# Macaron block on eight cores: score matmuls in head pairs on two 64-row halves, two copies of the query and key stacks

## The chip, the cores and the metric

One Trainium2 chip, all 8 cores, one program. Each core takes one of the four sequences and half of its 128-token query tiles. The time is device microseconds of the slowest core; a repeat of this kernel agrees within some 0.2%.

## What is computed

Three layers over `x` of 4 x 1024 tokens x 128 features, fp32: a causal FFN block (attention of 16 heads of 8, then four experts), a plain attention (ALiBi, 4 key heads, not causal), and the FFN block once more.

```python
x = x + 0.5 * _L0_ffn_ref(_layernorm(x), ...)
x = x + _L0_attn_ref(_layernorm(x), Wq, Wk, Wv, Wo)
x = x + 0.5 * _L0_ffn_ref(_layernorm(x), ...)
# _L0_ffn_ref:
q, k = _rms(heads(wq), qn_w), _rms(heads(wk), kn_w)            # 16 heads of 8
attn = softmax(where(causal, q @ k.T * HD ** -0.5, -inf))
x = x + (attn @ v) @ wo.T                                      # features 0..31 of the sum are 0
xf = _rms(x, n2_w); wts = top-2 of softmax(xf @ gate_w.T), normalized
o0 = gelu(xf @ e0_up.T) @ e0_down.T
o1 = silu(xf @ e1_w1.T) * (xf @ e1_w2.T) @ e1_down.T
o2 = gelu(gelu(gelu(xf @ e2_l1.T) @ e2_l2.T) @ e2_l3.T) @ e2_l4.T
o3 = gelu(gelu(xf @ e3_down.T) @ e3_up.T) @ e3_out.T
return x + sum of wts[e] * o_e                                 # features 0..31 of the sum are 0
# _L0_attn_ref: softmax(q @ k.T * scale + slope * (key - query)) @ v @ Wo
```

## The kernel before, in words

**Layers and units.** Both cores of a sequence compute the first two layers (l = 0, 1) for all 8 tiles, the last (l = 2) for their own 4. A layer's attention is cut into units `(a0, na, k0, nk, part)` of `UNITS`: `na` query tiles against `nk` key tiles, for each of 4 groups `g` of 4 heads. Layer 1's first four query tiles meet keys 0 to 3 and 4 to 7 in two parts.

**One unit.** The softmax is taken in two passes. A step `max` (L767) multiplies a query tile of one head with up to 512 keys into one PSUM bank; VectorE takes the negated maximum over the bank (L1062). In FFN layers a second matmul (L770) adds the causal mask. `split` (GpSimd, L1338) cuts the maxima into three bf16 parts, `turn` transposes them and a DMA writes them as extra rows of the query stack (L1454). Then `score` (L790) multiplies keys with queries, transposed, with the maximum already taken off by these rows; ScalarE takes the exponential into SBUF (L941). `values` (L810) multiplies four heads' exponentials with V in four groups of 32 columns, in fp32, and sums over key tiles in one of two PSUM banks kept for it; ScalarE copies the sums out (`evac`, L949), PE transposes them (`out`, L745) and VectorE divides (L1118).

**The stacks.** The operands of `max` and `score` are bf16. `p_split` cuts q and k into three bf16 parts in fp32 precision; `p_store` (L1424) writes them to DRAM, 12 DMAs for a chunk of tiles, and `stack` (L1442) reads them back as 48 rows per head (8 features x 6 products of parts), with 16 more rows for maxima, ALiBi and masks. `QS` holds two heads on rows 0 to 63 and 64 to 127. `KZ` is kept twice, each copy with one half of the rows zeroed (L1048), so a matmul over all 128 rows yields one head. There is one `QS` and one `KZ`: the stack step of layer l waits for the last score of layer l - 1.

**Experts.** For each chunk of two own tiles PE multiplies up (`m_up`, L913), VectorE copies each 256-column result to `HID` (L1270), and ScalarE takes GELU of several results at once in place (`m_gelu`, L1026), in three levels. `e1g` and `e1u` give the gated expert (L1020, L1259, L1264). `m_down` (L922) multiplies down.

**Order.** `all_steps()` lists each step's parts by engine with a cost, `plan()` runs a list scheduler with priorities `URGENCY` and returns the order of every engine's queue, the same on all cores; the other matmuls use 6 ring banks, of which the planner gives one to each step. Every engine, and SP with its DMAs, goes through its list in order.

Of the kernel before, what the change touches and what calls it, by code (L numbers as in the profile page):

```python
# [107 lines left out]
ROWS_HEADS = np.array([4 * g + 2 * q + e for e in range(2) for g in range(G) for q in range(2)])  # L108
# [32 lines left out]
RING = 6  # L141
# [28 lines left out]
def heads_at_once(n):  # L170

    return min(4, BANK // (n * P))


def score_steps(l, u, g, kt):

    n = next(p[2] for p in pieces(l, u) if p[0] == kt)
    many = heads_at_once(n)
    many = many if 4 % many == 0 else 1
    return [("score", l, u, g, kt, j, many) for j in range(0, 4, many)]  # L180


def last_scores(l, u, g):
    return score_steps(l, u, g, pieces(l, u)[-1][0])

# [16 lines left out]
def max_steps(l, u, g):  # L202
    a0, na, k0, nk, _ = UNITS[l][u]
    out = []
    for j in range(4):
        for a in range(a0, a0 + na):
            end = (k0 + nk) * P if not is_ffn(l) else (position(l, a) // 2 + 1) * 2 * P
            for lo in range(k0 * P, end, BANK):
                out.append(("max", l, u, g, j, a, lo, min(lo + BANK, end)))
    return out  # L210


def two_banks(l, u):

    return any(s[6] >= BANK and s[6] != UNITS[l][u][2] * P for s in max_steps(l, u, 0))
# [21 lines left out]
def made(l, c, w):  # L237
# [5 lines left out]
UPS1 = [("e0u", 0), ("e0u", 1), ("e2a", 0), ("e2a", 1), ("e3a", 0)]  # L243
UPSG = [("e1g", 0), ("e1u", 0), ("e1g", 1), ("e1u", 1)]
UPS2 = [("e3b", 0), ("e3b", 1), ("e2b", 0), ("e2b", 1)]
UPS3 = [("e2c", 0), ("e2c", 1)]
UPS = UPS1 + UPSG + UPS2 + UPS3
LEVEL_UPS = (UPS1, UPS2, UPS3)

LOADS = ["x0", "vectors", "w_early"] + [f"x{c}" for c in range(1, len(PREP[0]))] + ["heads", "keys0", "keys1", "rows0",  # L250
         "rows1", "w_late"]

URGENCY = {'m_up': 5.2,
           'm_ao': 19.6,
           'm_down': 16.8,
           'm_gate': 82.8,
           'ones': -24.8,
           'p_split': -3.2,
           'p_store': -3.2,
           'm_square': -6.3,  # L260
           'm_rexp': 17.8,
           'values': -24.9,
           'evac': 16.8,
           'm_u': 6.8,
           'p_sum': 16.0,
           'm_route': -4.5,
           'max': -2.2,
           'p_stats': -0.6,
           'score': 0.3,
           'm_out': 9.0,  # L270
           'p_qk': 3.5,
           'm_gelu': -3.5,
           'split': -5.8,
           'turn': 6.0,
           'stack': -1.2,
           'p_norm': 7.9,
           'zero': -21.2,
           'p_spread': -4.9,
           'p_root': -22.0,
           'out': 7.7,  # L280
           'm_norm': 22.1,
           'p_turn': 15.8,
           'm_x': 19.4,
           'm_yturn': 3.7,
           'load': 13.0,
           'p_square': 6.1,
           'm_logits': -0.2,
           'm_rms': -2.9}


TABLE = {"score": "exp", "m_rexp": "exp", "rescale": "exp", "m_up": "exp", "m_gelu": "gelu", "p_root": "sqrt"}
TABLE_US = 1.28
RELUCTANCE = 3.0
DMA_US = 2.2
LANDING = {("load", "x0"): 5.0, ("load", "x1"): 5.0, ("load", "x2"): 9.0, ("load", "w_early"): 7.0, ("load", "heads"): 7.0,
           ("load", "keys0"): 11.0, ("load", "keys1"): 11.0, ("load", "rows0"): 11.0, ("load", "rows1"): 11.0,
           ("load", "w_late"): 17.0, ("p_store",): 2.4, ("stack",): 4.0}
ISSUE_US = 0.6
SIGNAL = 0.2
RING_KINDS = ("max", "score", "turn", "out", "p_turn", "p_qk", "p_v", "p_sum", "p_spread", "m_aturn", "m_ao", "m_out",  # L300
              "m_yturn", "m_gate", "m_up", "m_down")
# [8 lines left out]
def all_steps():  # L310
# [6 lines left out]
    def ups(l, c, of):  # L317
        return [("m_up", l, c) + u for u in of]

# [5 lines left out]
    for e in range(2):  # L325
        step(("zero", e), ("v", 4.3, []))
# [6 lines left out]
    for i, (l, u, g) in enumerate(SEQ):  # L333
# [3 lines left out]
        maxed = [("v", s) for s in maxes]  # L337
        for s in maxes:
            _, _, _, _, j, a, lo, hi = s
            n = hi - lo  # L340
            ps = {("d", ("stack", l, c)) for c in chunks_over(l, (position(l, a), 1)) + chunks_over(l, (lo // P, n // P))}
            ps = sorted(ps) + [("v", ("zero", e)) for e in range(2)] + [("d", ("load", f"{k}{e}")) for e in range(2) for k in ("keys", "rows")]
            if part == 1:
                ps.append(("d", ("turn", l, u - 1, g)))
            tail = is_ffn(l) and hi == (position(l, a) // 2 + 1) * 2 * P
            step(s, ("t", 0.015 + n / 2400 + 0.07 * tail, ps),
                 ("v", 0.07 + n / 960, [("g", ("split",) + two)] if two else []))
# [1169 lines left out]
```

## Time and profile before

| | |
|---|---|
| median of 3 runs | 656.52 us (655.84 to 656.86) |
| profiled execution, span of the slowest core | 655.1 us (cores 650.4 to 655.1) |
| PE / PE weight loads busy | 569.1 / 308.5 us |
| DVE / ACT / POOL busy | 460.8 / 387.3 / 139.6 us |
| TensorE clock granted, mean of each core | 0.928 to 0.942 |

The profiled execution has no time of its own beside its span; the runs' median lies 1.4 us above the span, which is what lies around it. Busy time is the union of an engine's instructions: a matmul's record includes its way through the array, so records overlap, and PE busy all the time is not PE streaming all the time.

### The profile page before, as it was taken

The page shows a single profiled execution, that of the slowest core. Times are in us where ns is not written, and L with a number is a line of the kernel's source. Part 1 is how long each engine was busy: PE and PEld are TensorE (multiplying, and loading weights), DVE is VectorE, ACT ScalarE, POOL GpSimd, SP SyncE. Part 2 cuts the span into 40 slices and gives each one's busy share as a digit, 9 for nine tenths or more (in the row PEclk, how much of TensorE's full clock was granted, in tenths as well). Part 3 has the DMA queues.
Part 4 walks back from the last instruction along what each step waited for, and adds up shares of the span by engine and source line. Part 5 has one row for each costly group of instructions (what it writes and reads, how often), then busy time and mean ns, then how long its engine had stood idle before and what let it go on. Part 6 is the DMA issues. An engine that isn't in the chain of part 4 may idle for free.

```text
span 655.1 us, 12310 instructions; the slowest of 8 cores (650.4 to 655.1 us)
## 1 busy us (share of the span) xinstructions
PE 569.1 (87%) x4616; PEld 308.5 (47%) x4616; DVE 460.8 (70%) x1124; ACT 387.3 (59%) x717; POOL 139.6 (21%) x375
## 2 busy tenths in 40 slices
PE   1659869999999986879999999999998389999865
PEld 1535435665555554643332334444553245666544
DVE  7219949978886724798889989998831298685352
ACT  1424636687488592406876587667888055859521
POOL 3425413212122313112101000103041134221100
PEclk9668979999999997898999999999999599999976
DMA  8365620000000229322300000000032912200000
GB/s 159 118 101 103 118 31 3 3 3 2 3 1 2 51 31 141 74 30 49 50 2 2 3 2 1 3 3 2 2 71 32 125 27 39 39 3 2 11 0 9
DMA packets 37908, 23.72 MB, mean 36 GB/s; under 512 B 6760, under 2 KB 36696, under 8 KB 37720
## 3 DMA queue, kind: packets, MB, share of 16 engines
q1 hardware_dynamic: 37848, 22.92, 20.2%
q8 instruction: 37, 0.61, 0.4%
q14 instruction: 23, 0.19, 0.1%
HBM read 13.58 MB, written 8.91 MB: 34 GB/s over the span
## 4 chain that ended last, share of the span: by engine, by line
PE 68%; DVE 17%; DMA 4%; ACT 4%; POOL 3%; issue 2%; SPq 2%; POOLq 0%; DVEq 0%; ACTq 0%
PE PS L810 18%; PE PS L790 17%; PE PS L767 12%; DVE NM L1062 10%; PE PS L913 8%; PE PS L745 3%; PE PS L922 3%; DMA QS<-CTS 2%; DMA QS<-scratch_parts 2%; PE PS L833 2%; PE PS L770 1%; DVE KZ L1048 1%; DVE WS L1280 1%; PE PS L853 1%; SPq L1424 1%
## 5 line engine op out<-in xcount | busy, mean ns | idle before, releaser
L1062 DVE TENSOR_REDUCE NM<-PS 128x1 f32<-128x512 f32 (+1 forms) x544 | 313.1, 632 | 45.4 <-PE PS L770 28.8
L941 ACT ACTIVATE EXPS<-PS 128x512 f32<-128x512 f32 x496 | 267.9, 604 | 101.8 <-PE PS L790 98.9
L790 PE MATMUL PS<-QS,KZ 128*128 128x256 bf16 (+2 forms) x992 | 190.9, 276 | 11.1 <-DMA QS<-CTS 8.2
L767 PE MATMUL PS<-KZ,QS 128*128 128x512 bf16 (+1 forms) x544 | 181.6, 371 | 16.5 <-DMA QS<-scratch_parts 11.0
L810 PE MATMUL PS<-EXPS,V 128*32 128x256 f32 (+2 forms) x1984 | 156.2, 393 | 0.1
L790 PEld LDWEIGHTS PS<-QS,KZ 128*128 128x128 bf16 x992 | 77.6, 98 | 114.7 <-DVE NM L1062 29.3
L767 PEld LDWEIGHTS PS<-KZ,QS 128*128 128x128 bf16 x544 | 52.9, 100 | 71.0 <-DVE NM L1062 25.8
L913 PE MATMUL PS<-HID,W 128*128 128x256 f32 x228 | 64.0, 424 | 8.9 <-ACT HID L1026 4.8
L810 PEld LDWEIGHTS PS<-EXPS,V 128*32 128x32 f32 x1984 | 41.1, 109 | 53.7 <-issue 46.2
L1338 POOL CAST CT<-NM 128x8 bf16<-128x8 f32 (+2 forms) x44 | 8.4, 192 | 216.7 <-DVE NM L1073 117.1
L913 PEld LDWEIGHTS PS<-HID,W 128*128 128x128 f32 x228 | 44.5, 208 | 21.5 <-issue 4.9
L1324 POOL TENSOR_SCALAR_AFFINE_SELECT EXPS<-EXPS 128x512 f32<-128x512 f32 x48 | 30.6, 639 | 100.3 <-ACT EXPS L941 98.0
L1270 DVE COPY HID<-PS 128x256 f32<-128x256 f32 x66 | 26.8, 421 | 28.3 <-PE PS L913 28.0
L770 PE MATMUL PS<-negmask,identb 128*128 128x128 bf16 x192 | 42.4, 228 | 0.0
L931 ACT ACTIVATE hT<-PS 128x256 f32<-128x256 f32 (+1 forms) x10 | 4.2, 425 | 46.2 <-PE PS L745 46.1
L949 ACT ACTIVATE OT<-PS 128x256 f32<-128x256 f32 (+2 forms) x44 | 17.8, 404 | 21.5 <-PE PS L810 16.8
L1376 POOL TENSOR_TENSOR SQ<-QK,PARTS 128x256 f32<-128x256 f32 (+2 forms) x20 | 14.6, 744 | 59.0 <-ACT PARTS L995 58.9
L1026 ACT ACTIVATE HID<-HID 128x1280 f32<-128x1280 f32 (+2 forms) x18 | 17.7, 986 | 15.2 <-DVE HID L1270 15.1
L922 PE MATMUL PS<-W,HID 128*128 128x96 f32 x192 | 25.1, 292 | 1.5 <-ACT HID L1026 1.3
L922 PEld LDWEIGHTS PS<-W,HID 128*128 128x128 f32 x192 | 23.9, 206 | 4.1 <-DVE HID L1270 2.0
L1117 DVE RECIPROCAL RD<-PS 128x8 f32<-128x8 f32 (+1 forms) x36 | 7.0, 195 | 22.9 <-PE PS L745 22.6
L770 PEld LDWEIGHTS PS<-negmask,identb 128*128 128x128 bf16 x192 | 19.8, 103 | 1.3
(116 smaller groups left out, 478.9 us busy)
## 6 DMA issues: line engine op xcount, KB each, us to landing
KZ<-scratch_parts SPq DMA_DIRECT2D x16, 192.0 KB, 4.6
scratch_parts<-PARTS SPq DMA_DIRECT2D x30, 96.0 KB, 2.3
QS<-scratch_parts SPq DMA_DIRECT2D x14, 192.0 KB, 5.9
scratch_parts<-PARTS SPq DMA_DIRECT2D x36, 64.0 KB, 2.1
W<-weights SPq DMA_DIRECT2D x1, 2050.0 KB, 14.4
QS<-query_rows SPq DMA_DIRECT2D x6, 256.0 KB, 9.0
KZ<-scratch_parts SPq DMA_DIRECT2D x4, 384.0 KB, 8.6
scratch_parts<-PARTS SPq DMA_DIRECT2D x6, 192.0 KB, 3.0
```

The lines of the kernel that those rows point to most:

```text
L745: last = pe.transpose(to[:, t * P:(t + 1) * P], source(t), ident[:, :])
L767: last = pe.matmul(to[:, 0:hi - lo], QS[:, h // 2, a * P:(a + 1) * P], KZ[:, h % 2, h // 2, lo:hi], start=True, stop=not tail)
L770: last = pe.matmul(to[:, at - lo:at - lo + P], identb[:, :], negmask[:, :], start=False, stop=True)
L790: last = pe.matmul(to[:, k * n * P:(k + 1) * n * P], KZ[:, h % 2, h // 2, kt * P:(kt + 1) * P], QS[:, h // 2, lo * P:(lo + n) * P], start= ...
L810: last = pe.matmul(to[32 * j:32 * j + 32, (lo - a0) * P:na * P], V[:, l % 2, kt, VW * h:VW * h + 32], exps(l, u, g, kt)[:, j, :], start=(k ...
L913: last = pe.matmul(to, wcol(name, at, at + P), rows, start=(i == 0), stop=(i == len(src) - 1))
L922: last = pe.matmul(to[:, e * OUTW:(e + 1) * OUTW], hidden[:, k, t * P:(t + 1) * P], wcol(f"d{e}", k * D + KEEP0, (k + 1) * D), start=(k == ...
L941: act.activation(exps(l, u, g, kt)[:, j:j + many, :], ring_bank(s, many * n).rearrange("p (j n) -> p j n", j=many), ACT.Exp).then_inc(sm[" ...
L949: act.activation(OT[:, i % 2, 0:UNITS[l][u][1] * P], sums_bank(l, u, g), ACT.Copy).then_inc(sm["s_evac"], 1)
L1062: dve.tensor_reduce(NM[:, i % 2, (lo - k0 * P) // BANK, a - a0, j:j + 1], ring_bank(s, hi - lo), AXX, ALU.max, negate=True).then_inc(sm["v ...
L1270: dve.tensor_copy(m.RAW[name][:, k, 0:n], ring_bank(s, n)).then_inc(sm["v_work"], 1)
L1324: pool.affine_select(out=square, in_=square, compare_op=ALU.is_ge, fill=0.0, base=0, pattern=[[0, 4], [1, P]], channel_multiplier=-1).then ...
```

## The change

**Halves.** `max` and `score` are steps of a pair of heads. Each head's matmul reads only its own 64 rows of `QS` and of the one key stack `KS` (no zeroed copy); the two matmuls of a pair stand side by side on the two row halves of the array and write two neighbouring banks. The mask is added in four 64-row matmuls. One VectorE or ScalarE instruction reads both banks (`both_banks`), so 1024 columns where it was 512. By the instruction lists there are 248 maxima (544 before) and 280 exponentials (496; 64 of the new ones have 512 columns). The matmuls of `max` and `score` stay 544 and 992, each on 64 rows; mask matmuls go from 192 to 384.

**Stacks twice.** `QS` and `KS` are held twice, by the layer's parity; `stack` of layers 0 and 1 waits for no score, that of layer 2 for layer 0's last. The constant rows of both copies are loaded at the start (8 DMAs instead of 4), those of layer 2 with `rows2`.

**Ten DMAs a chunk.** 6 stores of 128 partitions (12 of 64) and 4 stack reads; a store leaves when its own part is cut, and q and k have semaphores of their own.

**GELU from PSUM.** One `m_up` is both 128-column halves, in one bank; ScalarE reads the bank with GELU and writes `HID`. The 66 copies L1270 are gone; GELUs are 36 (18 before). The two gated-expert operations read 512 columns at a time.

**One sums bank.** `values` has one bank instead of two; the ring has 7, three neighbouring pairs and one single.

**Planner.** Costs and `URGENCY` are new, and a small cost stands on a change between ways of cutting the array.

```diff
-ROWS = [(4 * g + 2 * q + e, d) for e in range(2) for d in range(HD) for g in range(G) for q in range(2)]
+ROWS = [(2 * m + e, d) for d in range(HD) for e in range(2) for m in range(H // 2)]
...
-RING = 6
+SUMS = 1
+RING = 8 - SUMS
+TAKEN_TOGETHER = {"max": True, "score": True}
...
+def score_steps(l, u, g, kt):
+    n = piece(l, u, kt)[2]
+    return [("score", l, u, g, kt, qs) for qs in (((0, 1),) if 2 * n * P <= BANK else ((0,), (1,)))]
...
-UPS1 = [("e0u", 0), ("e0u", 1), ("e2a", 0), ("e2a", 1), ("e3a", 0)]
+FROM_Y = ["e0u", "e2a", "e3a", "e1g", "e1u"]
+FROM_HIDDEN = {"e3b": "e3a", "e2b": "e2a", "e2c": "e2b"}
+STORES = {0: [(0, 3, 0), (3, 2, 2), (5, 1, 3)], 1: [(5, 1, 0), (3, 2, 2), (0, 3, 3)]}
...
-        QS = sb("QS", [P, H // 2, S], BF16)
-        KZ = sb("KZ", [P, 2, H // 2, S], BF16)
+        QS = sb("QS", [P, 2, H // 2, S], BF16)
+        KS = sb("KS", [P, 2, H // 2, S], BF16)
...
-                        last = pe.matmul(to[:, 0:hi - lo], QS[:, h // 2, a * P:(a + 1) * P], KZ[:, h % 2, h // 2, lo:hi],
-                                         start=True, stop=not tail)
-                        if tail:
-                            last = pe.matmul(to[:, at - lo:at - lo + P], identb[:, :], negmask[:, :], start=False, stop=True)
+                        for i, q in enumerate(qs):
+                            to = [ring_bank(s, BANK, e)[:, i * n:(i + 1) * n] for e in range(2)]
+                            for e in range(2):
+                                at = slice(HROWS * e, HROWS * (e + 1))
+                                last = pe.matmul(to[e], QS[at, par, 2 * g + q, a * P:(a + 1) * P], KS[at, par, 2 * g + q, lo:hi],
+                                                 start=True, stop=not tail)
+                            for e in range(2 * tail):
+                                at = slice(HROWS * e, HROWS * (e + 1))
+                                pe.matmul(to[e][:, own:own + P], identb[at, :], negmask[at, :], start=False, stop=False)
+                            for e in range(2 * tail):
+                                at = slice(HROWS * e, HROWS * (e + 1))
+                                last = pe.matmul(to[e][:, own:own + P], swapped[at, :], maskswap[at, :], start=False, stop=True)
...
+                                last = pe.matmul(ring_bank(s, BANK, e)[:, i * n * P:(i + 1) * n * P],
+                                                 KS[at, par, 2 * g + q, kt * P:(kt + 1) * P],
+                                                 QS[at, par, 2 * g + q, lo * P:(lo + n) * P], start=True, stop=True)
...
-                        act.activation(hidden, hidden, ACT.Gelu).then_inc(sm["s_gelu"], 1)
+                            act.activation(m.rows[name][:, :, 0:n], source, ACT.Gelu).then_inc(sm["s_up"], 1)
...
-                        dve.memset(KZ[HROWS * (1 - e):HROWS * (2 - e), e, :, :].bitcast(I32), 0).then_inc(sm["v_zero"], 1)
...
+                            dve.tensor_reduce(least, both_banks(of, many * n).rearrange("p e (q n) -> p e q n", q=many), AXX, ALU.max,
+                                              negate=True).then_inc(sm["v_ring"], 1)
...
-                            for e in range(2):
-                                half = slice(HROWS * e, HROWS * (e + 1))
-                                parts = PARTS[half, w, 0:times, 0:n]
+                        sp.dma_start(SCR[l, c, w][at:at + times].rearrange("s p t -> p s t"), parts)\
+                            .then_inc(sm[f"d_scratch{l}{c}{w}"], 16)
...
-                        if l:
-                            sp.wait_ge(sm["t_scores"], latest("t", last_scores(l - 1, len(UNITS[l - 1]) - 1, G - 1)))
+                        if l >= 2:
+                            sp.wait_ge(sm["t_scores"], latest("t", last_scores(l - 2, len(UNITS[l - 2]) - 1, G - 1)))
```

How the lists move. SP's list at the start, before, behind the loads (the digits behind `scratch_parts` are layer, chunk, and 0 for q or 1 for k):

```order
L1424 DMA scratch_parts001<-PARTS 64x3x256 x2
L1424 DMA scratch_parts001<-PARTS 64x2x256 x2
L1424 DMA scratch_parts001<-PARTS 64x256 x2
L1424 DMA scratch_parts010<-PARTS 64x3x256 x2
L1424 DMA scratch_parts010<-PARTS 64x2x256 x2
L1424 DMA scratch_parts010<-PARTS 64x256 x2
L1442 DMA KZ<-scratch_parts001 48x8x256
L1442 DMA QS<-scratch_parts000 48x8x256
```

The same place now:

```order
L1543 DMA scratch_parts000<-PARTS 128x3x256
L1543 DMA scratch_parts001<-PARTS 128x256
L1543 DMA scratch_parts000<-PARTS 128x2x256
L1543 DMA scratch_parts001<-PARTS 128x2x256
L1543 DMA scratch_parts000<-PARTS 128x256
L1543 DMA scratch_parts001<-PARTS 128x3x256
L1554 DMA QS<-scratch_parts000 48x8x256 x2
L1554 DMA KS<-scratch_parts001 48x8x256 x2
L1543 DMA scratch_parts010<-PARTS 128x3x256
```

The reads of chunk 0 stood behind six stores of chunk 1, and stand ahead of them now.

PE's list where layer 0 ends, before (L767 without an L770 behind it is a maximum of layer 1; L913 and L922 are experts, L745 with AO the last transpose of layer 0's attention):

```order
L790 MATMUL PS<-QS,KZ 128x256 x8
L913 MATMUL PS<-HID,W 128x256 x4
L810 MATMUL PS<-EXPS,V 32x256 x12
L922 MATMUL PS<-W,HID 128x96 x16
...
L745 MATMUL PS<-ident,AO 128x128 x2
...
L913 MATMUL PS<-HID,W 128x256 x7
L767 MATMUL PS<-KZ,QS 128x512 x4
L913 MATMUL PS<-HID,W 128x256 x8
L767 MATMUL PS<-KZ,QS 128x512 x7
```

And now, from behind the experts of layer 0's third chunk on:

```order
L1024 MATMUL PS<-W,HID 128x96 x16
L881 MATMUL PS<-identb,CT 24x128 x2
L893 MATMUL PS<-QS,KS 128x256 x4
L865 MATMUL PS<-KS,QS 128x512 x2
L914 MATMUL PS<-EXPS,V 32x256 x4
L893 MATMUL PS<-QS,KS 128x256 x4
L865 MATMUL PS<-KS,QS 128x512 x2
L914 MATMUL PS<-EXPS,V 32x256 x4
```

Layer 1's maxima (L865) stood behind layer 0's last values (L810, x12) and part of its last experts; they now stand among layer 0's last scores (L893) and values (L914). PE also changes between ways of cutting the array more often: counted over its steps 500 changes between 32-column groups and the rest before, 620 among row halves, column groups and the whole array now.

## Rows read from the trace of the kernel before

**Rows 1.** The page, part 1: busy us and share of the span by engine.
```profile
PE 569.1 (87%) x4616; PEld 308.5 (47%) x4616; DVE 460.8 (70%) x1124; ACT 387.3 (59%) x717; POOL 139.6 (21%) x375
```

**Rows 2.** Windows by stage: PE, PEld, DVE, ACT, POOL busy; clock, DMA share, GB/s.
```profile
0.00:50.00 50.00, 22.80 (x88) 17.85 (x89) 19.11 (x47) 12.99 (x25) 17.78 (x37) 0.76 0.61 125
50.00:246.00 196.00, 183.59 (x1550) 104.61 (x1548) 149.63 (x393) 132.68 (x235) 52.58 (x135) 0.97 0.17 29
246.00:295.00 49.00, 36.98 (x186) 24.99 (x186) 35.76 (x97) 12.66 (x23) 10.23 (x22) 0.81 0.52 81
295.00:494.00 199.00, 196.40 (x1438) 79.85 (x1437) 166.94 (x338) 146.58 (x284) 26.98 (x88) 0.99 0.08 16
494.00:527.00 33.00, 19.84 (x163) 10.17 (x162) 8.66 (x25) 13.99 (x31) 5.68 (x14) 0.74 0.62 88
527.00:617.00 90.00, 86.59 (x1072) 52.92 (x1076) 66.72 (x177) 62.11 (x112) 24.24 (x76) 1.00 0.09 17
617.00:655.00 38.00, 22.90 (x131) 18.11 (x131) 14.03 (x50) 6.26 (x10) 2.12 (x4) 0.74 0.02 4
```

**Rows 3.** Chain, 397 to 405 us: start, us, what, in order of time.
```profile
401.77 0.33 PE PS L790 x2
402.10 0.22 PE PS L767
402.31 0.22 PE PS L790 x2
...
403.83 1.00 PE PS L810 x8
```

**Rows 4.** Groups by line and form: busy us, mean ns; idle before, releaser.
```profile
L1062 DVE TENSOR_REDUCE NM<-PS 128x1 f32<-128x512 f32 x448 | 280.0, 680 | 39.7 <-PE PS L770 23.2 <-PE PS L767 14.6
L941 ACT ACTIVATE EXPS<-PS 128x512 f32<-128x512 f32 x496 | 267.9, 604 | 101.8 <-PE PS L790 98.9
...
L790 PEld LDWEIGHTS PS<-QS,KZ 128*128 128x128 bf16 x992 | 77.6, 98 | 114.7 <-DVE NM L1062 29.3 <-issue 29.0 <-ACT EXPS L941 12.5
...
L1062 DVE TENSOR_REDUCE NM<-PS 128x1 f32<-128x256 f32 x96 | 34.1, 410 | 5.7 <-PE PS L770 5.6
...
L1270 DVE COPY HID<-PS 128x256 f32<-128x256 f32 x66 | 26.8, 421 | 28.3 <-PE PS L913 28.0
...
L949 ACT ACTIVATE OT<-PS 128x256 f32<-128x256 f32 x28 | 10.8, 385 | 10.1 <-PE PS L810 9.5
```

**Rows 5.** The page, part 5: the GELUs.
```profile
L1026 ACT ACTIVATE HID<-HID 128x1280 f32<-128x1280 f32 (+2 forms) x18 | 17.7, 986 | 15.2 <-DVE HID L1270 15.1
```

**Rows 6.** Timeline, 0 to 50 us: start, us, engine, instruction [idle before].
```profile
6.09 3.47 DVE L1048 MEMSET KZ<- 64x4096 int32 x1 [0.91 <-issue]
...
24.93 1.29 POOL L1376 TENSOR_TENSOR PARTS<-SQ,PARTS 128x256 bf16<-128x256 f32 x2
...
25.62 15.45 SPq L1424 DMA_DIRECT2D scratch_parts<-PARTS  x18
...
41.12 0.59 SPq L1442 DMA_DIRECT2D KZ<-scratch_parts  x1
...
49.42 0.39 PE L767 MATMUL PS<-KZ,QS 128*128 128x256 bf16 x1
```

**Rows 7.** DMA issues: KB each, median us to landing.
```profile
KZ<-scratch_parts SPq DMA_DIRECT2D x16, 192.0 KB, 4.6
scratch_parts<-PARTS SPq DMA_DIRECT2D x30, 96.0 KB, 2.3
...
KZ<-key_rows SPq DMA_DIRECT2D x2, 256.0 KB, 7.3
...
X<-x SPq DMA_DIRECT2D x2, 128.0 KB, 2.9
```

**Rows 8.** Timeline where layer 2 starts.
```profile
503.22 0.63 SPq L1437 DMA_DIRECT2D QS<-query_rows  x1
...
519.09 0.11 PEld L767 LDWEIGHTS PS<-KZ,QS 128*128 128x128 bf16 x1 [11.28 <-DMA QS<-scratch_parts]
```

More of the change, by code:

```diff
@@ L240, in made @@
     return (lo // 2, n // 2) if l == 2 and w == 0 else (lo, n)
-UPS1 = [("e0u", 0), ("e0u", 1), ("e2a", 0), ("e2a", 1), ("e3a", 0)]
[L244 to L288, printed above, removed]
@@ L528, in plan @@
     free_at = dict.fromkeys("tsvgd", 0.0)
-    banks, bank, before, last = list(range(RING)), {}, {}, {}
-    running, start, now, table = [], {}, 0.0, None
+    banks, bank, before, last, empties = list(range(SUMS, 8)), {}, {}, {}, {}
+    running, start, now, table, cut = [], {}, 0.0, "exp", "whole"
     for op in ops:
@@ L535, in plan @@
         for e in "tsvgd":
-            can = [op for op in ready[e] if banks or e != "t" or op[1][0] not in RING_KINDS]
-            if not can or free_at[e] > now + 1e-9:
+            if free_at[e] > now + 1e-9:
                 continue
-            other = {o: e == "s" and TABLE.get(o[1][0], table) != table for o in can}
-            op = max(can, key=lambda o: way[o] - RELUCTANCE * other[o])
-            load_us = TABLE_US * other[op]
-            table = TABLE.get(op[1][0], table) if e == "s" else table
@@ L543, in plan @@
-            ready[e].remove(op)
-            if e == "t" and op[1][0] in RING_KINDS:
-                n = banks.pop(0)
-                bank[op[1]], before[op[1]] = n, last.get(n)
-                last[n] = op[1]
+            can = [op for op in ready[e] if e != "t" or op[1] not in emptied or choose(op[1])]
+            if not can:
+                continue
+            cost = {}
+            for o in can:
+                cost[o] = 0.0
+                if e == "s" and table not in TABLES.get(table_of(o), (table,)):
+                    cost[o] = RELUCTANCE
+                elif e == "t" and CUT.get(o[1][0], "whole") != cut:
+                    cost[o] = CUT_RELUCTANCE
@@ new lines, in plan @@
+            op = max(can, key=lambda o: way[o] - cost[o])
+            more = 0.0
+            if e == "s" and cost[op]:
+                more, table = TABLE_US, TABLES[table_of(op)][0]
+            if e == "t":
+                more, cut = CUT_US * (cost[op] > 0), CUT.get(op[1][0], "whole")
+            ready[e].remove(op)
+            if e == "t" and op[1] in emptied:
+                got = choose(op[1])
+                for n in got:
+                    banks.remove(n)
+                bank[op[1]], before[op[1]] = tuple(got), [last[n] for n in got if n in last]
+                for n, k in zip(got, emptied[op[1]] * 2 if len(emptied[op[1]]) < len(got) else emptied[op[1]]):
+                    last[n] = k
+                    empties.setdefault(k, []).append(n)
@@ L558, in plan @@
             continue
-        e, name = op
-        if name in bank and e == [k for k in inside[name] if k != "d"][-1]:
-            banks.append(bank[name])
+        banks += empties.get(op, [])
         for u in waiting[op]:
@@ L566, in plan @@
     assert sum(map(len, order.values())) == len(ops), [op for op in ops if open_[op]][:20]
-    return order, bank, before, inside, start
+    return order, bank, before, start
 SIGNALS = {("t", "score"): "t_scores", ("t", "values"): "t_values",
```

560 lines of the change are left out of this document (329 added, 231 removed).

## Prediction, made before the changed kernel ran

> **What bounds the kernel now.** I read the page first, then windows by stage, then the chain inside a full stage, and last the waits at the seams. No engine is busy all the span: PE 87%, DVE 70%, ACT 59% [rows 1]. The windows [rows 2] show why a mean misleads. In the full stages (50 to 246, 295 to 494, 527 to 617) PE is busy 184 of 196, 196 of 199 and 87 of 90 us at a granted clock of 0.97 or more. Is that PE at work, or records that overlap? The chain at 400 us answers: a maximum of 512 columns follows two scores of 256 every 0.22 us, a group of values takes 1.00 us, and no other engine stands between [rows 3]. So PE streams without a break there, and DVE (167 of 199) is next, ACT (147) close behind. Between lie a start of 50 us, two seams of 49 and 33 us where all engines are part idle and the clock falls to 0.81 and 0.74, and a tail of 38 us.
>
> **The change, part by part.**
>
> *Halves on PE.* A 512-column matmul costs 0.22 us, 256 columns half of that [rows 3]. Maxima: 448 x 0.217 + 96 x 0.109 = 108 us. Scores: 608 x 0.109 + 128 x 0.217 + 256 x 0.054 = 108 us. If two halves stream side by side, half goes: 108 us less. That no row shows for row halves; the nearest is the group of values: eight records (four heads, two passes each) of 512 fp32 columns in 1.00 us [rows 3], which one after another, at no less than 0.217 us each, would be 1.74 us or more. So parts of the array do run together here. Bounds: 0 (no overlap) to 108 us less; I take 108, by that nearest row. The masks double in number but stand in pairs: nothing. More changes of cutting: scores behind values took 0.33 instead of 0.22 us [rows 3], so 0.11 us for each of 120 more: +13 us. The Trainium skill (TensorEngine Tiling (Array Packing), Key Properties) says that a change of tiling mode drains TensorE, which speaks against cutting ever smaller steps differently; the 0.11 us are in line with that, and by the rule alone, without a size, the sum would be the same. PE: about 95 us less.
>
> *DVE.* Maxima busy 280.0 us for 448 and 34.1 for 96 [rows 4]: 0.625 and 0.355 us in place, so 1.055 ns a column and 0.085 us fixed. 296 fewer instructions: 25 us less. Copies of the experts: 26.8 us less [rows 4]. Zeroing: 6.9 us less [rows 6]. Gated operations halved in number: 1. Together 60: 461 becomes 401.
>
> *ACT.* An exponential holds it 267.9 / 496 = 0.540 us; 256 more columns cost 604 - 385 = 219 ns, so 512 more 0.44 us and a merge saves 0.10 [rows 4]. 216 merges: 22 us less. GELU from PSUM: 30 of 512 and 6 of 256 columns are 30 x 0.60 + 6 x 0.385 = 20 us against 17.7 [rows 5], with other forms' times. ACT: 387 becomes about 367.
>
> *One sums bank.* The next unit's first values wait for the copy out (0.385 us [rows 4] and two signals, some 0.7 us), 43 times: 0 to 30 us of PE. The step `out` of the same unit waited for that copy before too, and scores and maxima can be queued between, so I take 5 us, inside the fill below. If no other step stands ready there, 30 us come back.
>
> *Start.* Stats waited for the second memset to 9.5 us [rows 6], while x is there after 0.8 + 2.9 us [rows 7]: up to 5.6 us. The last parts of chunk 0 were cut at 26.2, the reads issued at 41.1 and the first maximum came at 49.4 [rows 6]: on SP stood 12 stores at 0.66 us and six of the next chunk, which waited for GpSimd. Now two stores follow the last cut: 26.2 - 5.6 + 1.3 + 2.3 landing + 2.5 issue + 5 landing [rows 7] = 32 us. Against it stand four more constant loads of 256 KB (7.3 us each, together [rows 7]) ahead of the stores; I give back 5: the first maximum at 37, 12 us earlier. Bounds: 4 to 17.
>
> *Seams.* Layer 2's constants and stack were issued at 503 us, behind layer 1's last score, and PE waited 11.3 us for them [rows 8]. With two copies both seams lose their reason: the order lists put layer 1's maxima among layer 0's last scores. What is left of the 82 us is the work in them: DVE 35.8 + 8.7 - 5 = 39 us, PE 57 us at the low clock, some 44 at the full one [rows 2]. I take 42: 40 us less. Late next is the stack of layer 1's third chunk, covered by the 32 pair maxima of the first part; without that cover some 20 us return.
>
> *Full stages.* A slot is now a pair of banks, three of them. A maximum holds it 0.39 (matmul) + 1.22 us, a score 0.39 + 1.04, so one of each 3.3 us with signals, and 4.3 when a group of values stands ahead of each on PE: 4.3 / 3 = 1.43 us for a pair of each. Layer 1 has 128 of each: 183 us, against DVE's 167 - 11 = 156 and PE's 196 - 46 = 150 [rows 2]. Between 156 and 183 I take 177 (was 199: 22 less). Layer 0: DVE 150 - 22 = 128, ACT 133 - 9 = 124, PE 184 - 28 = 156; its stage held a wait for queries, so 158 (38 less). Layer 2: DVE 58, PE 72: 76 (14 less).
>
> *Tail.* No copies, and a level's GELU no longer waits for all its results: 66 copies over six chunks are 4.5 us in the last one [rows 4]. 4 us less; PE's fp32 matmuls at the low clock remain.
>
> **Sum:** 12 + 38 + 40 + 22 + 14 + 4 = 130 us, span 655 to 525, and with the 1.4 us by which the median stands above this execution's span, 526 us.
>
> **Rivals.**
>
> *A. The halves do not run side by side*, or weight loads fill what they free. PE then keeps its 569 us of busy time and gets 13 more; start, seams and tail still save 56, less copies and fewer instructions help engines that were not the bound. 656 - 56 + 13 - some 8 for waits on DVE: 605 us. For it: no row shows row halves. Against: the values row. Chance 0.10.
>
> *B. Three slots and one sums bank starve the engines.* If each of a slot's two uses also waits for a group of values of 1.00 us [rows 3], a pair of each costs (3.3 + 2) / 3 = 1.77 us: layer 1's stage 226 instead of 177. 526 + 49 = 575 us. For it: before, six single banks served the same engines. Against: the order was planned for these slots. Chance 0.13.
>
> *C. The seams stay.* SP's list is one queue; stack reads that wait for stores hold the `turn` DMAs behind them, and the first maxima of the next layer then wait as now. With half the seams' gain and 10 us of queue waits: 526 + 20 + 10 = 556 us. That the change does not do what it says belongs here. Chance 0.12.
>
> *D. Slower.* Each 64-row weight load stops the stream. Now 98 ns loads lie beside matmuls (PEld busy 80 of 199 us while PE is busy 196 [rows 2, 4]). If in halves the load of the next pair must wait for the running one and the halves don't overlap either, 1536 loads x 0.098 = 150 us are exposed: 605 + 150 = 755 us. It ends slower than before from 0.033 us exposed per load on. The Trainium skill (TensorE: Matmul & The Clock Gate, What overlaps and what doesn't) says a weight load overlaps a running matmul only in another row group; the full-array loads here contradict it, since a stream of 0.22 us steps leaves no gap for them [rows 3]. Chance 0.03.
>
> *Forecast.* Chance 0.62 that it ends within 25 us of 526 as summed, or below it.
>
> **How the numbers follow.** The predicted time is the forecast's, 526 us. Lower end: DVE's 401 us with 34 us of tail and 37 of start (14 and 12 of these busy) at 93% fill is 71 + 375 / 0.93 = 474; so 480. Upper end: C and B at 556 and 575 are in, A at 605 is half in with its own spread, D is out; 592 leaves some 0.12 above and 0.06 below. 0.2% is about what a measurement of this kernel can tell from no change. Faster holds for the forecast, A, B, C: 0.96 with their tails; same 0.01; slower 0.03.
>
> **What would show it.** Right: the two matmuls of a pair start within some 10 ns of each other and the chain in a full stage no longer reads PE alone but DVE L1168 and ACT L1045; first maximum near 37 us; DVE busy near 401, ACT 367, L1168 some 1.22 us each; no slice of PE at half in the middle of the span; layer 1 maxima ahead of layer 0's last values. Wrong: a pair taking 0.43 us on PE (A); long waits of PE for L1168 or L1045 with both of these idle too (B); PE waiting on DMA at the layers' seams (C); gaps before each L893 with PEld busy (D).

## The result, and the profile after

The changed kernel takes 577.95 us (median of 4 runs, 576.82 to 579.28) against 656.39 us (655.84 to 656.86) of the kernel before beside it: a ratio of 0.879, 95% interval 0.877 to 0.882. That is 78 us less, where the forecast had 130 us less and 526 us. In some executions of a kernel one die shows a lower granted clock and takes longer; every time and ratio here and below is of the others.

The page of the changed kernel, part 1: busy us and share of the span, 575.7 us on core 5 (cores 569.4 to 575.7, mean granted clock 0.929 to 0.955).

```profile
PE 489.0 (85%) x4808; PEld 238.0 (41%) x4808; DVE 406.1 (71%) x748; ACT 370.4 (64%) x513; POOL 140.2 (24%) x381
```

Against [rows 1], PE is down 80 us, DVE 55, ACT 17: nearly the 95, 60 and 20 of the prediction. So the removed work is gone. What did not come is the fill: the engines are idle for more of the shorter span than was assumed.

Groups of the changed kernel by line and form; columns as in [rows 4].

```profile
L1168 DVE TENSOR_REDUCE NM<-PS 128x2 f32<-128x1024 f32 x224 | 265.2, 1215 | 41.5 <-PE PS L865 25.6 <-PE PS L872 13.7 <-POOL CT L1462 0.8
...
L1045 ACT ACTIVATE EXPS<-PS 128x1024 f32<-128x1024 f32 x216 | 212.8, 1030 | 75.1 <-PE PS L893 73.0
...
L865 PE MATMUL PS<-KS,QS 64*128 64x512 bf16 x448 | 86.7, 404 | 11.8 <-ACT EXPS L1045 5.7 <-DVE NM L1168 5.3
```

A reduction over two banks takes 1.215 us and an exponential 1.03, as worked out (1.22 and 1.04).

The chain of the changed kernel in layer 1: start, us, what.

```profile
371.88 0.32 PE PS L893 x4
372.20 0.22 PE PS L865 x2
...
373.74 0.57 PE PS L914 x8
...
374.89 1.03 ACT EXPS L1045
375.92 0.04 issue
375.97 0.41 PE PS L893 x4
376.38 0.02 issue
376.40 0.92 ACT EXPS L1045
377.32 0.00 issue
377.32 1.03 ACT EXPS L1045
```

The pair of maxima (L865 x2, 512 columns each) takes 0.22 us on the chain, as much as one of them took in [rows 3]. The halves do run side by side. In the whole trace the two records of a pair start 3 ns apart (median). What is new stands behind: PE, which did not leave the chain in the stretch of [rows 3], waits for an exponential, gives four score matmuls (two pairs), and waits for two more exponentials.

Windows of the changed kernel by stage. The bounds are the first reduction of each layer (38.5, 204.8, 432.2) and the last exponential of each (225.3, 452.2, 546.3); columns as in [rows 2].

```profile
0.00:38.50 38.50, 19.31 (x76) 13.49 (x78) 10.66 (x42) 12.05 (x24) 18.49 (x43) 0.71 0.90 189
38.50:204.80 166.30, 150.85 (x1544) 84.08 (x1544) 132.71 (x249) 111.67 (x145) 50.34 (x131) 0.95 0.22 45
204.80:225.30 20.50, 19.62 (x226) 7.04 (x225) 15.25 (x26) 18.49 (x26) 6.47 (x14) 1.00 0.05 14
225.30:432.20 206.90, 177.56 (x1438) 63.36 (x1438) 169.36 (x260) 136.27 (x166) 30.67 (x92) 0.93 0.15 30
432.20:452.20 20.00, 19.96 (x272) 9.60 (x266) 10.50 (x19) 17.86 (x24) 3.48 (x15) 1.00 0.01 3
452.20:546.30 94.10, 83.85 (x1174) 46.02 (x1174) 58.48 (x123) 65.23 (x117) 28.62 (x82) 0.95 0.13 29
546.30:575.70 29.40, 17.83 (x111) 14.36 (x102) 9.14 (x35) 8.84 (x14) 2.11 (x4) 0.88 0.02 5
```

Layer 1's maxima now begin 20 us before layer 0's last exponential, layer 2's 20 us before layer 1's: the layers overlap at the seams. But in the longest stage (225 to 432) no engine is full: PE 178, DVE 169 and ACT 136 of 207 us. Before, PE was busy 196 of 199 there [rows 2].

The same bounds in both traces give the balance, in us:

| | before | after | measured | forecast |
|---|---|---|---|---|
| start to first reduction | 49.9 | 38.5 | -11.4 | -12 |
| first reduction to last exponential of layer 2 | 566.4 | 507.8 | -58.6 | -114 |
| tail | 38.8 | 29.4 | -9.4 | -4 |
| sum | 655.1 | 575.7 | -79.4 | -130 |

The whole miss is in the middle row: 55 us, of which the tail gives 5 back.

A stretch of the chain early in layer 1 shows what fills it.

```profile
267.20 2.37 DVE NM L1168 x2
269.56 0.05 issue
269.61 0.41 PE PS L893 x2
270.02 0.02 issue
270.04 3.44 ACT EXPS L1045 x4
...
279.18 8.02 DVE NM L1168 x7
```

DVE and ACT take turns as the bound: two reductions, scores, four exponentials, and later seven reductions in a row. A queue in fixed order makes PE wait for whichever comes next in its list. Over the whole stage (225 to 432) PE is idle for 29.3 us; VectorE is busy in 28.1 of these, and PE, VectorE and ScalarE are never idle all at once. So the engines wait for each other in turn.

### The profile page after: what moved, and what is told of

The parts are those of the page before. It is cut to its first block, busy times and chain, and to the rows that moved or that the text cites. A ratio compares the mean times of both kernels' runs of the same rounds, so it can differ in the third digit from the quotient of the medians.

```text
span 575.7 us, 11945 instructions; the slowest of 8 cores (569.4 to 575.7 us)
## 1 busy us (share of the span) xinstructions
PE 489.0 (85%) x4808; PEld 238.0 (41%) x4808; DVE 406.1 (71%) x748; ACT 370.4 (64%) x513; POOL 140.2 (24%) x381
## 4 chain that ended last, share of the span: by engine, by line
PE 54%; DVE 21%; ACT 12%; issue 5%; POOL 3%; DMA 3%; SPq 1%; POOLq 0%; DVEq 0%; ACTq 0%
PE PS L914 16%; DVE NM L1168 15%; PE PS L893 9%; ACT EXPS L1045 8%; PE PS L1015 8%; PE PS L865 8%; PE PS L840 4%; PE PS L1024 3%; DMA scratch_parts<-PARTS 2%; PE PS L937 1%; DVE WS L1385 1%; PE PS L957 1%; PE PS L881 1%; DMA KS<-scratch_parts 1%; DVE WD L1381 1%
## 5 line engine op out<-in xcount | busy, mean ns | idle before, releaser
L1168 DVE TENSOR_REDUCE NM<-PS 128x2 f32<-128x1024 f32 (+1 forms) x248 | 293.2, 1215 | 60.5 <-PE PS L872 31.2
L1045 ACT ACTIVATE EXPS<-PS 128x1024 f32<-128x1024 f32 (+1 forms) x280 | 247.6, 933 | 90.6 <-PE PS L893 88.4
L914 PE MATMUL PS<-EXPS,V 128*32 128x256 f32 (+2 forms) x1984 | 161.3, 403 | 3.0 <-ACT EXPS L1045 2.0
L893 PE MATMUL PS<-QS,KS 64*128 64x256 bf16 (+2 forms) x992 | 104.0, 283 | 28.4 <-DVE NM L1168 16.1
L865 PE MATMUL PS<-KS,QS 64*128 64x512 bf16 (+1 forms) x544 | 100.9, 389 | 18.5 <-ACT EXPS L1045 5.9
L893 PEld LDWEIGHTS PS<-QS,KS 64*128 64x128 bf16 x992 | 32.5, 95 | 118.1 <-issue 38.4
L914 PEld LDWEIGHTS PS<-EXPS,V 128*32 128x32 f32 x1984 | 41.7, 110 | 51.9 <-issue 35.5
L865 PEld LDWEIGHTS PS<-KS,QS 64*128 64x128 bf16 x544 | 26.2, 97 | 73.1 <-issue 24.4
L1133 ACT ACTIVATE HID<-PS 128x512 f32<-128x512 f32 (+1 forms) x36 | 19.6, 561 | 18.4 <-PE PS L1015 18.3
L840 PE MATMUL PS<-ident,OT 128*128 128x128 f32 x96 | 19.5, 292 | 5.3 <-ACT OT L1056 3.7
L869 PE MATMUL PS<-negmask,identb 64*128 64x128 bf16 x192 | 23.0, 234 | 0.0
L872 PE MATMUL PS<-maskswap,swapped 64*128 64x128 bf16 x192 | 23.0, 234 | 0.0
L1226 DVE RECIPROCAL RD<-PS 128x8 f32<-128x8 f32 (+1 forms) x36 | 7.0, 195 | 20.6 <-PE PS L840 20.4
```

What stands on the lines that cost most here:

```text
L840: last = pe.transpose(to[:, t * P:(t + 1) * P], source(t), ident[:, :])
L865: last = pe.matmul(to[e], QS[at, par, 2 * g + q, a * P:(a + 1) * P], KS[at, par, 2 * g + q, lo:hi], start=True, stop=not tail)
L869: pe.matmul(to[e][:, own:own + P], identb[at, :], negmask[at, :], start=False, stop=False)
L872: last = pe.matmul(to[e][:, own:own + P], swapped[at, :], maskswap[at, :], start=False, stop=True)
L893: last = pe.matmul(ring_bank(s, BANK, e)[:, i * n * P:(i + 1) * n * P], KS[at, par, 2 * g + q, kt * P:(kt + 1) * P], QS[at, par, 2 * g + q ...
L914: last = pe.matmul(to[32 * j:32 * j + 32, (lo - a0) * P:na * P], V[:, l % 2, kt, VW * h:VW * h + 32], exps(l, u, g, kt)[:, j, :], start=(k ...
```

## The experiments

Twelve kernels ran, each with the kernel before beside it on the same chip; ratios are to that. Two theories stand against each other in the expectations. Theory P says that what is missing is the order of the lists, fixed in advance with a wrong cost. Theory S says that the slots (three pairs of banks, and one sums bank) limit the full stages whatever the order.

### Is it the planner's cost of `values`?

The planner counts 0.03 + 0.43 us for a group of values of 512 columns; it takes 1.00 us [rows 3], and 0.57 for 256 columns (chain above). The first experiment mends that cost alone.

```diff
-step(v, ("t", 0.03 + 0.43 * w / BANK, exps + ready + free + ...))
+step(v, ("t", 0.14 + 0.86 * w / BANK, exps + ready + free + ...))
```

> One number of the changed kernel's planner is altered: the cost of a `values` step, 0.03 + 0.43 us per 512 columns, becomes 0.14 + 0.86, which is what the traces show (1.00 us for 512, 0.57 for 256). Priorities stay. Theory P (the planned order underrates PE, so steps stand where PE is late, and the full stages are underfilled for that): clearly faster, 555 to 572. Theory S (three pair slots and one sums bank limit the full stages whatever the order): within 1% of 578. A new order under old priorities may also be worse by luck, up to 585.

Measured: 590.91 us, ratio 0.900 (0.897 to 0.902), 13 us slower than the change. That is outside all the expected ranges. `URGENCY` is a table of priorities found for one set of costs; with another cost the same table gives another order, here a worse one. So the next two are a pair: a table found by a search with the mended cost, and one with the old cost kept.

```diff
-step(v, ("t", 0.03 + 0.43 * w / BANK, exps + ready + free + ...))
+step(v, ("t", 0.14 + 0.86 * w / BANK, exps + ready + free + ...))
...
-URGENCY = {'m_up': 58.5, 'm_ao': 70.2, 'm_down': 22.2, 'm_gate': 307.8,
+URGENCY = {'m_up': 59.0, 'm_ao': 305.4, 'm_down': -3.1, 'm_gate': 760.8,
...
```

> The `values` cost as in e1 (0.14 + 0.86 us per 512 columns) and a new table of priorities URGENCY, chosen for that cost; nothing else differs from the changed kernel. Theory P: with true costs an order exists that fills the full stages better: 540 to 560. Theory S: the slots limit whatever the order, 570 or more.

> A control for the new priorities of e7 (554.95 us against the changed kernel's 577.95): a table of priorities URGENCY found by the same search, but with the planner's `values` cost left at 0.03 + 0.43 us per 512 columns. If the understated cost is the cause (theory P), this table gives nothing: 570 to 590. If e7's gain was only a better table, whatever the cost, this one gains as well: 550 to 562.

Measured: **554.95 us** (554.26 to 555.25), ratio 0.844 (0.842 to 0.846), with mended cost and new table; 579.86 us (579.05 to 583.56), ratio 0.884 (0.880 to 0.889), with a new table and the old cost. Between these kernels only the order differs, and with it a few table loads of ScalarE (two or three more). 23 us of the missing 52 are that. Theory P's range holds in both (540 to 560, 570 to 590). Theory S had 570 or more for the first, so the slots do not limit whatever the order. Page, part 1, of the first:

```profile
PE 477.6 (86%) x4808; PEld 236.4 (43%) x4808; DVE 404.7 (73%) x748; ACT 374.1 (68%) x515; POOL 140.0 (25%) x381
```

Its window of the longest stage:

```profile
226.00:419.80 193.80, 170.22 (x1470) 62.43 (x1464) 162.53 (x258) 143.01 (x172) 30.28 (x94) 0.98 0.13 25
```

Beside the same stage above: 194 instead of 207 us, the granted clock 0.98 instead of 0.93, and PE's busy time 7 us less for no fewer matmuls. This kernel beats both others. A caution: each is one table, and the second search stayed near the change's own table while the first went far from it, so part of the 25 us between them may be the searches and not the cost. That the order is worth 23 us is shown; that the wrong cost was the reason for the bad order is likely, not shown.

### Is it VectorE?

In this kernel VectorE reads at most 256 of the 512 columns of each maximum, and the exponential's scale is 1e-3 so that values stay finite; its maxima and exponentials are not the reference's.

```diff
-both_banks(of, many * n).rearrange("p e (q n) -> p e q n", q=many)
+both_banks(of, many * n).rearrange("p e (q n) -> p e q n", q=many)[:, :, :, 0:min(n, 2 * P)]
```

> VectorE reads at most 256 of each head's 512 columns for the maximum (half of the keys is left out of it; exponential with scale 0.001 to stay finite), so 224 of the 248 instructions read 512 columns instead of 1024: DVE busy 406 minus about 121. Order unchanged. If DVE limits the full stages: 540 or less. Theory P (PE is what is waited for, in a planned order that expects DVE to be slow): 560 to 572.

Measured: 560.16 us, ratio 0.853 (0.851 to 0.855). VectorE's busy time fell by 110 us, and the time by 18.

```profile
PE 480.8 (86%) x4808; PEld 238.2 (43%) x4808; DVE 295.8 (53%) x748; ACT 367.9 (66%) x513; POOL 140.1 (25%) x381
```

That is at the lower edge of theory P's 560 to 572. So VectorE is not the bound of the whole: where it is out of the way, others are next. The same cut in the better order:

> The order of the new priorities (554.95 us), and VectorE reads at most 256 of the 512 columns of each maximum; the exponential's scale is 1e-3 so that values stay finite, and the maxima and exponentials are not the reference's. VectorE's busy time falls from 405 to about 285 us, PE and ScalarE keep theirs. Theory P (what is left over the forecast is order and slots, with TensorE ahead of VectorE in the chain): VectorE stands in 22% of the chain of the new order, and most of what it gives up falls to TensorE at once, as in the old order where 121 us less busy gave 18: 535 to 547 us. Rival V (with the better order VectorE has become the bound): 22% of the chain is 122 us, of which 40% go: about 505 us. No gain at all (over 550) would say that TensorE's own stream bounds the new order.

Measured: 542.37 us, ratio 0.826 (0.823 to 0.828): 13 us for 107 us less of VectorE, inside theory P's 535 to 547. Rival V falls. Both orders were planned with the long maxima; what an order planned for the short ones would give was not tried.

### Are the halves the gain?

Each matmul of `max` and `score` reads all 128 rows, so that two cannot stand side by side; the products then hold two heads' sums, the exponential's scale is 1e-3, and the values are not the reference's.

```diff
-last = pe.matmul(to[e], QS[at, par, 2 * g + q, a * P:(a + 1) * P], KS[at, par, 2 * g + q, lo:hi],
+last = pe.matmul(to[e], QS[:, par, 2 * g + q, a * P:(a + 1) * P], KS[:, par, 2 * g + q, lo:hi],
```

> The matmuls of `max` and `score` use all 128 rows again (both heads of the pair are summed, so the values are not the reference's; the exponential has a scale of 0.001 to stay finite), in the same order, with the same banks and readers. The two of a pair then can't stand side by side. PE streams 108 us more. If PE is the engine the full stages wait for (theory P), 578 becomes 640 or more; if DVE, ACT or the slots limit, PE has room and the time stays under 610. My rival A had priced the halves at this difference.

Measured: 643.08 us, ratio 0.978 (0.975 to 0.981). Its chain in layer 1:

```profile
332.79 0.54 PE PS L893 x2
333.32 0.43 PE PS L865 x2
333.76 1.00 PE PS L914 x8
```

A pair of maxima takes 0.43 us there and 0.22 in the change. Everything else of the change, with its order, is worth 15 us (657.95 of before beside it); halves side by side are worth 65 more. The order is that planned for the halves, so some of the 65 may be the order and not the halves.

### The other parts, undone one at a time

Two sums banks, and a ring of 6, so three pairs without the single bank (`SUMS = 2`):

> SUMS = 2: two sums banks and a ring of three pairs without the single bank; costs and priorities as in the changed kernel. If one sums bank is what starves PE (theory S, its first half), faster by some 10 us or more: 560 to 568. If the single ring bank matters more (transposes and expert results then take a bank out of a pair), slower: 585 to 610. Theory P: slower, since nothing of the costs is mended.

Measured: 621.29 us, ratio 0.946 (0.944 to 0.948), 43 us slower, beyond the 585 to 610 expected for this outcome. In this order the bank is worth far more in the ring than the wait for a copy costs. The priorities were not found anew, so some of the 43 may be that.

The stacks wait for the last score of the layer before (in plan and queue), held twice or not:

```diff
-free = [... for s in last_scores(l - 2, len(UNITS[l - 2]) - 1, G - 1)] if l >= 2 else []
+free = [... for s in last_scores(l - 1, len(UNITS[l - 1]) - 1, G - 1)] if l else []
```

> The stack steps of a layer wait again for the last score of the layer before, as with one copy; all else (halves, pairs, stores) stays. If the second copy is what removed the seams, the seams come back: PE, DVE and ACT idle together for some 15 us at each, 578 becomes 600 to 620. If the seams went mainly through the faster stores and stack reads, under 590.

Measured: 610.44 us, ratio 0.930 (0.927 to 0.932), 32.5 us slower. Windows of its first seam:

```profile
220.90:242.90 22.00, 15.94 (x68) 11.34 (x67) 5.42 (x28) 9.80 (x18) 5.30 (x9) 0.69 1.02 161
242.90:277.90 35.00, 20.98 (x100) 9.52 (x98) 30.58 (x40) 3.86 (x8) 4.31 (x13) 0.62 0.04 7
```

In these 57 us, from the end of layer 0's last exponential (220.9) to the end of layer 1's first, ACT is busy 14 us and the clock is at 0.69 and 0.62: the hole of [rows 2] is back. No exponential runs for 55.7 us of them (52.2 in the kernel before). In the change the first gap is 5.7 us, but two exponentials later stands a second one of 17.0 us, in which PE does layer 0's last experts. Windows of the change from its last exponential of layer 0 on:

```profile
225.30:233.00 7.70, 5.95 (x46) 2.12 (x46) 7.67 (x11) 3.33 (x6) 2.51 (x4) 0.88 0.79 138
233.00:250.00 17.00, 16.52 (x68) 10.21 (x68) 11.65 (x33) 8.19 (x13) 2.34 (x7) 0.75 0.24 46
```

And the same place in the better order (the 554.95 us kernel):

```profile
226.00:250.00 24.00, 22.78 (x150) 11.75 (x144) 18.07 (x43) 20.18 (x26) 4.43 (x13) 1.00 0.15 23
```

So the second copy shortens the first seam and does not by itself close it; the better order fills it, with ACT busy 20 of 24 us instead of 12 of 25 and the clock at 1.00.

One instruction per bank on VectorE and ScalarE, matmuls as in the change (`TAKEN_TOGETHER` false for both):

> The two banks of a pair are read by two instructions again (TAKEN_TOGETHER False for both), any two free banks make a pair. The fixed costs come back: DVE busy 406 + about 21 = 427, ACT 370 + about 22 = 392. If DVE and ACT time limits (my forecast), 578 becomes 595 to 605; if the tying of neighbouring banks costs more than it saves (theory S), 570 or less, since a bank is free again as soon as its own reader is done.

Measured: 621.8 us (618.05 to 623.58), ratio 0.947 (0.944 to 0.950), outside both expected ranges. Its groups by line and form:

```profile
L1171 DVE TENSOR_REDUCE NM<-PS 128x1 f32<-128x512 f32 x448 | 279.7, 681 | 54.7 <-PE PS L865 32.4 <-PE PS L872 21.4
L1048 ACT ACTIVATE EXPS<-PS 128x512 f32<-128x512 f32 x432 | 224.6, 614 | 93.6 <-PE PS L893 91.6
```

DVE is 20 us busier and ACT 12, and the time 44 us longer, more than the engines' busy time says. Why is not shown: the time that a pair of banks is held, the plan, the order and the signals all change with it.

### Shorter values on TensorE

V and the exponentials in bf16 instead of fp32, so that one pass takes the place of two; results differ by the precision of bf16.

```diff
-V = sb("V", [P, 2, T, H * VW + 32 - VW], FP32)
-EXPS = sb("EXPS", [P, 4, EXPS_COLS], FP32)
+V = sb("V", [P, 2, T, H * VW + 32 - VW], BF16)
+EXPS = sb("EXPS", [P, 4, EXPS_COLS], BF16)
```

> Exponentials and V are kept in bf16, so `values` is one pass instead of fp32's two slow ones; precision is lost, nothing is left out; the order is the changed kernel's. A group of 256 columns then streams some 0.11 us plus the change of cutting, instead of 0.57: PE busy 489 minus about 110. The planner's cost then is nearly true. Theory P, by which the full stages lose what `values` takes on PE beyond the planned cost: 525 to 540, my forecast's figure. Theory S (slots and sums bank): the slots are freed somewhat sooner too, but 560 or more.

Measured: 568.62 us, ratio 0.866 (0.863 to 0.869): 9 us less than the change. That is in theory S's range (560 or more) and far above theory P's. But PE's busy time is only 34 us less, where about 110 was expected, and the mean granted clock is down from 0.929-0.955 to 0.821-0.887. Then the same in the better order:

> The order of the new priorities, with V and the exponentials in bf16, so that a group of values takes about half the time on TensorE (0.3 instead of 0.57 us for 256 columns); results differ from the reference by the precision of bf16. In the old order that took 34 us off PE's busy time, gave 9 us, and the mean granted clock fell from 0.93-0.955 to 0.82-0.89. If that fall comes with any thinning of TensorE's work, it comes here too (0.82 to 0.90 mean) and 540 to 550 us result. If it belonged to the holes of the old order, the clock stays at 0.92 or more and 515 to 535 us result.

Measured: 560.52 us, ratio 0.855 (0.852 to 0.858): **slower** by 5.6 us than with fp32 values, whose ratio's interval ends at 0.846, and above both expected ranges (515 to 550); the clock of 0.856 to 0.886 is as expected for a fall with any thinning of TensorE's work. One stretch of layer 1, first with fp32 values (the order's own kernel), then with bf16:

```profile
250.00:400.00 150.00, 129.39 (x1114) 44.56 (x1114) 125.68 (x193) 108.64 (x130) 21.47 (x67) 0.98 0.07 17
```

```profile
250.00:400.00 150.00, 115.50 (x864) 43.11 (x864) 127.04 (x193) 109.87 (x133) 22.01 (x70) 0.85 0.07 19
```

A mean of 0.85 is made of the two levels, 2.4 and 1.2 GHz. Windows of 3 us of the bf16 kernel show the switching:

```profile
301.00:304.00 3.00, 2.17 (x16) 0.81 (x14) 3.00 (x3) 2.17 (x4) 0.00 (x0) 1.00 0.00 0
304.00:307.00 3.00, 1.77 (x14) 0.53 (x14) 2.86 (x10) 3.00 (x4) 0.84 (x4) 1.00 0.00 0
307.00:310.00 3.00, 2.72 (x24) 0.89 (x24) 2.61 (x5) 2.48 (x4) 0.00 (x0) 1.00 0.01 2
310.00:313.00 3.00, 2.01 (x12) 0.34 (x10) 3.00 (x4) 1.02 (x1) 0.00 (x0) 0.78 0.02 5
313.00:316.00 3.00, 2.77 (x16) 1.19 (x12) 2.29 (x4) 1.62 (x2) 0.00 (x0) 0.50 0.00 0
316.00:319.00 3.00, 2.31 (x12) 0.32 (x8) 2.90 (x7) 2.05 (x2) 0.00 (x0) 0.50 0.02 5
319.00:322.00 3.00, 2.94 (x20) 0.90 (x18) 2.28 (x7) 2.87 (x4) 0.84 (x4) 0.51 0.00 0
322.00:325.00 3.00, 1.87 (x16) 0.50 (x14) 2.83 (x4) 2.24 (x4) 0.00 (x0) 1.00 0.01 4
```

PE was busy 2.2, 1.8, 2.7 and 2.0 of 3 us when the clock fell to 1.2 GHz, without one long idle before it (its longest between 300 and 312 us is 0.94 us); it stayed there some 10 us and came back behind a stretch in which PE was busy 2.9 of 3. The Trainium skill (TensorE: Matmul & The Clock Gate, A second HAM failure mode: psum-queue depth-cycling) tells of a like case: in a bf16 kernel with banks cycled through, TensorE idles for moments between groups often enough that its clock goes up and down. The rows here agree. Is that the reason, or do bf16 exponentials cost something themselves? The last experiment issues each bf16 group twice into the same sums; numerator and denominator both double.

```diff
-for j in range(4):
+for j, again in ((j, again) for again in range(2) for j in range(4)):
...
-                 exps(l, u, g, kt)[:, j, :], start=(kt == kts[0]), stop=(kt == kts[-1]))
+                 exps(l, u, g, kt)[:, j, :], start=(kt == kts[0] and not again),
+                 stop=(kt == kts[-1] and again == 1))
```

> The kernel of e12_new_order_values_bf16 (560.52 us, mean clock 0.856 to 0.886) with each group of values issued twice into the same sums: numerator and denominator both double, so the quotient keeps its value, and only TensorE gets work that nothing needs (992 matmuls more, two passes of a group again as in fp32). Theory K (the clock fell because TensorE was less busy, and its fall took back what the shorter values gave): the clock comes back to 0.94 or more, the other matmuls get their old durations (L865 at 512 columns 390 instead of 432 ns) and the time is 551 to 558 us, so more work on TensorE costs nothing or is even a few us faster. Rival R (bf16 exponentials themselves cost something, for instance on ScalarE or GpSimd, or in the weight loads): the clock or the waits stay as they are and the doubled work is added: 565 to 585 us.

Measured: 554.1 us (553.47 to 557.39), ratio 0.843 (0.837 to 0.849). 992 matmuls that nothing needs, and the median is 6 us shorter; the mean clocks are 0.908 to 0.962. The same stretch:

```profile
250.00:400.00 150.00, 117.75 (x1128) 41.27 (x1124) 128.66 (x191) 106.99 (x131) 23.98 (x72) 0.91 0.09 22
```

The maxima of 512 columns in the three kernels, with fp32 values, bf16 values, and bf16 values twice:

```profile
L865 PE MATMUL PS<-KS,QS 64*128 64x512 bf16 x448 | 83.8, 388 | 12.3 <-DVE NM L1168 7.0 <-ACT EXPS L1045 2.4 <-DVE CTS L1198 0.8
L865 PE MATMUL PS<-KS,QS 64*128 64x512 bf16 x448 | 94.5, 432 | 25.1 <-DVE NM L1168 10.7 <-ACT EXPS L1045 9.1 <-ACT HID L1133 2.2
L865 PE MATMUL PS<-KS,QS 64*128 64x512 bf16 x448 | 90.3, 412 | 20.4 <-DVE NM L1169 9.4 <-ACT EXPS L1046 6.0 <-ACT HID L1134 1.9
```

Theory K's time held (551 to 558 us), rival R's 565 to 585 falls. K's sizes were too bold: the clock came back only partly (0.94 expected), and a 512-column maximum takes 412 ns, between the 388 with fp32 values and the 432 with bf16 ones. Could the bf16 kernel be slower because its order was planned for the longer fp32 groups? All three kernels have the same order in every queue, and there a shorter step by itself delays no other; so the loss has to come from steps that grew longer, as these maxima did. That is an argument and not a run. What an order planned for bf16 would give was not tried. The intervals of the ratios of this and the kernel with single bf16 values do not overlap, if narrowly (0.849 and 0.852).

## Why the prediction was right, and where it was wrong

The range, the direction and rival D's rejection held; the forecast was 52 us too fast, and what it gave a chance of 0.62 (within 25 us of 526, or below) did not happen. The range of 480 to 592 held because it took in the prices of rivals B and C, not because the sum was right. By its steps:

- **Halves on PE: right.** A pair of 512 columns in 0.22 us. PE's busy time fell by 80 instead of 95 us in the change and by 91 in the better order, where the clock is higher. Rival A's case, the halves not side by side, came out at 643 us and not 605, since the change's other parts alone give 15 us and not the 51 of the rival's sum.
- **DVE and ACT: right**, 406 against 401 us and 370 against 367.
- **Start: right** (first maximum at 37.41 us, forecast 37), with its terms shifted. The chain of the changed kernel, 20 to 38 us:

```profile
20.29 9.81 DMA scratch_parts<-PARTS
...
31.51 5.66 DMA KS<-scratch_parts
```

  The last part was cut at 20.3 us, where 20.6 was reckoned, so the early stats came as said. The store then took 9.8 us to issue and land, where 1.3 and 2.3 stood; the DMA share of the start is 0.90. The 5 us given back for more loads nearly cover these 6.2; that the loads are the reason was not tried.
- **Seams: right in kind, too bold in size.** Putting the waits back costs 32.5 us, where 40 was reckoned, and in the change a stretch of 25 us at the first seam is still thin (windows above). Rival C's case is that experiment. Its price of 30 us was right; it came out at 610 and not 556 because the sum under it was too low.
- **Tail: too small a term**, 9.4 for 4 us. The granted clock there is 0.88 for 0.74 [rows 2]; what of the gain is the clock and what the copies was not separated.
- **One sums bank: a gain and not a cost**, as far as one order shows: the bank it frees is worth up to 43 us in the ring. The 5 us themselves were not measured.
- **Full stages: wrong.** "Between 156 and 183 I take 177" for layer 1, 158 for layer 0 and 76 for layer 2, with 42 us of seam work between, made 453 us from first maximum to last exponential; it was 508. The step took each stage's time from the fullest engine, or from slots at an even pace, and never asked whether the order lists could keep that pace. With PE's excess gone, three engines busy 136 to 178 us share 207, and the order counts. PE itself was reckoned at 150 us for layer 1 and is busy 178 of the 207; its stretch is not quite the same work as before, since the seams moved. With a cost of `values` near what is measured and priorities found for it, the middle is 482 us (40.1 to 522.4): 25 of the 55 us come back. Rival B named slots and values in front of them and came out at 575, near the measured 578. That nearness is luck: its mechanism is a longer slot cycle, it put all 49 us into layer 1's stage (226 us), which measured 207, and its sign, long waits of PE with VectorE and ScalarE both idle, is absent there. With the same slots another order takes 23 us off. For the other 29 us slots are not ruled out: without the ring's single bank, or with the banks read apart, the kernel is 43 and 44 us slower.

**What stays open.** 555 against 526 us. Less VectorE gives 13 us of it, shorter values none. A third table might give more, and so might a better order with less VectorE work or bf16 values; none was tried. No single engine or slot was shown to hold the last 29 us.

## What to carry to other kernels

When a change takes the fullest engine from 99% to 86%, don't reckon the new time from the next fullest one: ask what makes the queues' order, and measure every cost in a planner against the trace before trusting its list. A table of priorities belongs to its costs: with the cost alone mended this kernel became 13 us slower, with both 23 us faster. And when TensorE is no longer full, its clock is a term of the sum: here shortening its work further, in the same order, made the kernel 5.6 us slower, and work that nothing needs made it 6 us faster again.

## What the runs showed of the hardware that was not expected

- Work that nothing needs on TensorE can pay: 560.5 us with 3816 matmuls, 554.1 with 4808, clock 0.856-0.886 and 0.908-0.962.
- With bf16 values the granted clock fell to 1.2 GHz in the middle of a full stage, behind windows of 3 us in which TensorE was busy 1.8 to 2.7; the same order with fp32 values keeps a mean of 0.98 from 250 to 400 us, where bf16 values have 0.85.
- Two matmuls of 512 columns on the two 64-row halves take 0.22 us together, with their weight loads (PEld busy 32.5 and 26.2 us for 992 and 544 of them) beside them. The Trainium skill (TensorEngine Tiling (Array Packing), Key Properties) says that different tiles load weights and multiply in parallel; the trace agrees.
- The store of chunk 0's last part took 9.8 us to issue and land at the start, at a DMA share of 0.90; over the whole kernel stores of 128 and 192 KB land in a median of 2.0 and 2.5 us.
